# Graph layer with linear attention on one core: Q and V of twelve tiles beside G, and one run of steps for all gathered chunks

### What is the reference?

```python
Q = relu(x @ Wq + bq)
V = x @ Wv + bv
# _former(Q, V)
Q = relu(layer_norm(Q))
H = sum(Q, axis=1, keepdims=True) ** 2
H = pi / (2 * 2 * (max(H) - min(H))) * H
cosQ, sinQ = Q * cos(H), Q * sin(H)
att = cosQ @ (cosQ.T @ V) + sinQ @ (sinQ.T @ V)
norm = cosQ @ sum(cosQ, axis=0)[:, None] + sinQ @ sum(sinQ, axis=0)[:, None] + 1e-10
# _gcn: deg = number of edges into a node, dinv = rsqrt(deg)
gcn = segment_sum((x @ Wg)[src] * (dinv[src] * dinv[dst])[:, None], dst, N) + bg
y = relu(layer_norm(att / norm + gcn + V) * gamma + beta)
out = layer_norm(x + y)
```

### Which lines change?

Tiles of Q and V are now made in another place. For the last 12 tiles (37 to 48) they are made in the first phase, each right after its G, from the turned x that is still in SBUF: V in one PSUM bank, Q in another, each freed before the next tile's product; these tiles' turned x is no longer stored and loaded again. Their Q lies in the room of the first 12 node tiles, so tile t has number (t + 12) mod 49 in the order of Q. The other 37 tiles go on beside the chunks. The rounds and stages become one run of steps, one chunk a step (882), with tiles begun at fixed steps: Q/V every 6 steps, cos every 10/3, sin every 3, output every 7. The steps between stages also have a chunk each. The last output tile starts at step 872 and takes its graph sum straight from SBUF.

```diff
-    QV_STEPS, COS_STEPS, SIN_STEPS, OUT_STEPS = 3, 6, 6, 3
-    QV_LOOPS, COS_LOOPS, SIN_LOOPS = FULL // 3, FULL // 6, FULL // 6
-    OUT_LOOPS = FULL // 3
-    COS_SEQ = QV_LOOPS + 1
-    SIN_SEQ = COS_SEQ + COS_LOOPS
-    OUT_SEQ = SIN_SEQ + SIN_LOOPS
-    assert B == 4 and TAIL and FULL == 48 and OUT_SEQ + OUT_LOOPS == TILES
-    assert 3 * GROUP * HIST_TILES <= COLS and 3 * STAIRS * HIST_TILES <= D and CHUNKS + PER_TILE <= COLS and PER_TILE % RING == 0 == PER_TILE % HOT
+    FUSED = 12
+    QV_TILES = TILES - FUSED
+    QV_RING = 3
+    STEPS = TILES * PER_TILE
+    HEAD, DRAIN = 6 * QV_RING, 24
+    LAST_QV = 6 * (QV_TILES - 1 - QV_RING)
+    ANGLES = LAST_QV + 9
+    COS_AT = ANGLES + 7
+    COS_END = COS_AT + 10 * (TILES - 1) // 3 + 3
+    SIN_AT = COS_END + 6
+    SIN_END = SIN_AT + 3 * (TILES - 1) + 3
+    OUT_AT = SIN_END + 6
...
+        def qv_at(t):
+            return 6 * (t - QV_RING)
+
+        def cos_at(t):
+            return COS_AT + 10 * t // 3
+
+        def sin_at(t):
+            return SIN_AT + 3 * t
+
+        def out_at(n):
+            return OUT_AT + 7 * n
...
+        def v_slot(t):
+            return t % QV_RING if t < QV_TILES else 1 + nth(t) % 2
+
+        def v_stores_before(t):
+            return t // QV_RING + (v_slot(t) > 0) * (FUSED // 2) if t < QV_TILES else nth(t) // 2
+
+        def in_flight(begin, tiles, q):
+
+            for t in range(tiles):
+                if 0 <= q - begin(t) <= DRAIN:
+                    yield t, q - begin(t)
...
-                sp.wait_ge(s["q_summed"], freed(t, QV_STEPS))
+                sp.wait_ge(s["q_summed"], done(nth(FULL - QV_RING + j)) if t < QV_RING else freed(nth(t), QV_RING))
...
-                xt_store(t)
+                if t < QV_TILES:
+                    xt_store(t)
                 for n in range(pairs_until(t - 2), pairs_until(t - 1)):
                     table_store(n)
-            first_x_load(0)
-            first_x_load(1)
-            first_x_load(2)
+            for n in range(4):
+                sp.wait_ge(xt_stored[n], 16 * len(range(n, QV_TILES, 4)))
+            for t in range(QV_RING):
+                x_load(t, t)
...
+                if t - 4 < QV_TILES:
+                    act.wait_ge(xt_stored[t % 4], t // 4 * 16)
+                else:
+                    act.wait_ge(s["q_summed"], done(nth(t - 4)))
...
+            def v_keep(t):
+
+                slot = v_slot(t)
+                dve.wait_ge(v_stored[slot], v_stores_before(t) * 16)
+                dve.wait_ge(s["v_summed"], done(nth(t)))
+                dve.tensor_tensor(stage[:, 3 + slot, :], banks[2 + t % QV_RING if t < QV_TILES else 5][:, :], bias[:, 1, :],
+                                  ALU.add).then_inc(s["v_kept"], 1)
+
+            def q_bias(t):
+                dve.wait_ge(s["q_summed"], done(nth(t)))
+                dve.tensor_tensor(q_tile(t), banks[5 + t % QV_RING if t < QV_TILES else 0][:, :], bias[:, 0, :],
+                                  ALU.add).then_inc(s["q_biased"], 1)
...
+            def beside_g(u):
+                if QV_TILES <= u - 1 < TILES:
+                    v_keep(u - 1)
+                    q_bias(u - 1)
+                if QV_TILES <= u - 2 < TILES:
+                    q_variance(u - 2)
+                if QV_TILES <= u - 3 < TILES:
+                    q_factors(u - 3)
...
-                dve.wait_ge(oc_loaded[j], n // 4 * 16 + 16)
-                link(dve.scalar_tensor_tensor(z, banks[3 + 2 * slot][:, :], stats[:, 4 + slot, 4:5], z,
-                                              ALU.mult, ALU.add))
+                if n < FULL:
+                    dve.wait_ge(oc_loaded[j], n // 4 * 16 + 16)
+                else:
+                    dve.wait_ge(o_stored[j], n // 4 * 16)
+                    dve.wait_ge(s["gcn_combined"], done(n))
+                link(dve.scalar_tensor_tensor(z, banks[3 + 2 * slot][:, :], stats[:, 4 + slot, 4:5],
+                                              z if n < FULL else combine[:, 0:D], ALU.mult, ALU.add))
...
+            for q in range(-HEAD, STEPS + DRAIN):
+                seq, k = q // PER_TILE, q % PER_TILE
+                if 0 <= q < STEPS:
+                    if k == AHEAD:
+                        surplus = surplus_of(dve, seq)
+                    chunk(seq, k)
+                    if k == PER_TILE - 1:
+                        extra_chunks(seq, surplus)
+                    if k == 1 and seq > 0:
+                        combine_tile(seq - 1)
+                    if k == 16:
+                        add_own(seq)
+                if q == STEPS:
+                    combine_tile(FULL)
+                for t, at in in_flight(qv_at, QV_TILES, q):
+                    if at == 4:
+                        v_keep(t)
+                    if at == late(t, 7):
+                        q_bias(t)
+                    if at == late(t, 10):
+                        q_variance(t)
+                    if at == late(t, 13):
+                        q_factors(t)
+                if q == ANGLES:
+                    spread_extremes()
...
+            def qv_beside_g(t):
+                if t == QV_TILES:
+                    pe.wait_ge(s["raw_split"], 1 + 2 * B)
+                else:
+                    pe.wait_ge(s["v_kept"], done(nth(t) - 1))
+                x_product(banks[5], t % 4, range(B), 2).then_inc(s["v_summed"], 1)
+                if t > QV_TILES:
+                    pe.wait_ge(s["q_biased"], done(nth(t) - 1))
+                x_product(banks[0], t % 4, range(B), 0).then_inc(s["q_summed"], 1)
...
+                if t >= QV_TILES:
+                    qv_beside_g(t)
...
+            for q in range(-HEAD, STEPS + DRAIN):
+                seq, k = q // PER_TILE, q % PER_TILE
+                for t, at in in_flight(qv_at, QV_TILES, q):
+                    qv_step(t, at)
+                if q == ANGLES:
+                    turn_extremes()
+                if q == ANGLES + 1:
+                    spread_factor()
+                if q == COS_AT:
+                    m_begin(0)
+                for t, at in in_flight(cos_at, TILES, q):
+                    m_step(0, t, at)
+                if q == COS_END:
+                    turn_sums()
+                if q == SIN_AT:
+                    m_begin(1)
+                for t, at in in_flight(sin_at, TILES, q):
+                    m_step(1, t, at)
+                if q == SIN_END:
+                    o_turn(0, 0)
+                if q == OUT_AT:
+                    pe.wait_ge(s["moment_split"], 8)
+                for n, at in in_flight(out_at, TILES, q):
+                    out_step(n, at)
+                if q == 0:
+                    pe.wait_ge(s["q_biased"], done(FUSED - 1))
+                if 0 <= q < STEPS:
+                    if k == AHEAD:
+                        surplus = surplus_of(pe, seq)
+                    chunk(seq, k)
+                    if k == PER_TILE - 1:
+                        end_tile(seq, surplus)
```

More of the change, by code:

```diff
@@ L276, in chunk_number, with nth, q_tile, out_late @@
             return seq * PER_TILE + k
[L278 to L293, removed]
+        def nth(t):
+            return (t + FUSED) % TILES
+        def q_tile(t):
+            return tile_of(nodes, nth(t))
+        def qv_at(t):
[6 more added lines that the diff above has]
+            return OUT_AT + 7 * n
+        def out_late(n, at):
+            return at if n < FULL else at + max(0, STEPS - 8 - out_at(FULL))
+        def late(t, at):
+            return at - 2 - at // 3 if t == QV_TILES - 1 and at > 4 else at
+        def v_slot(t):
[6 more added lines that the diff above has]
+                    yield t, q - begin(t)
         @block.sync
@@ L385, in combine_load, with v_load, combined_load @@
                 sp.dma_start(combine[:, :], dram_rows(values, seq, P)).then_inc(s["combine_loaded"], 16)
[L388 to L411, removed]
-                sp.wait_ge(s["m_split"], freed(g, 2))
[L413 to L438, removed]
+            def v_load(g, t):
+                sp.wait_ge(s["m_split"], freed(g, 2))
+                sp.dma_start(stage[:, g % 2, :], dram_rows(values, t, P)).then_inc(mv_loaded[g % 2], 16)
+            def combined_load(n):
                 sp.wait_ge(o_stored[n % 4], n // 4 * 16)
@@ L621, in _ @@
                     pair_hi(n)
+                beside_g(t)
             for n in range(pairs_until(TILES - 1), TILES):
                 pair_hi(n)
+            for u in (TILES, TILES + 1, TILES + 2):
+                beside_g(u)
             def store_combined(seq):
[L627 to L634, removed]
@@ L665, in _, with m_round @@
[L665 to L675, removed]
+                act.wait_ge(s["gcn_combined"], done(seq))
+                act.dma_start(dram_rows(combined, seq, P), combine[:, 0:D]).then_inc(s["combined_stored"], 16)
+            def m_round(sweep, t):
+                g = t + sweep * TILES
+                slot = g % 2
@@ L745, in _ @@
-            o_round(0, 0)
-            out_round(0)
```

(267 more changed lines are left out.)

321 lines of the change are left out of this document (83 added, 238 removed).

### What did one profiled run look like?

The page is one execution under the profiler, slowest core; times in us unless marked ns, Lnnn a source line. Parts: engine busy times, 40 slices in busy tenths (PEclk is TensorE's granted clock), DMA queues, the critical chain, the costliest instruction groups (busy, mean ns, idle before and its releaser), DMA issues.

```text
span 1673.3 us, 24840 instructions
## 1 busy us (share of the span) xinstructions
PE 1529.7 (91%) x7715; PEld 1029.2 (62%) x7715; DVE 1114.9 (67%) x3259; ACT 624.5 (37%) x1419; POOL 922.9 (55%) x1019
## 2 busy tenths in 40 slices
PE   5788965799999999969999989999899999999995
PEld 3566743466666666636666656666577777777774
DVE  6999755366556655655555555666588888888785
ACT  5999776122222222222222222323233343433333
POOL 1000000576677777757767647777476666676660
PEclk9999987799999999979999989999899999999998
DMA  6444466899999999978888859989689888988883
GB/s 228 142 152 155 165 246 235 262 308 316 327 320 314 328 320 318 315 220 254 271 255 262 256 182 286 292 288 292 195 273 291 276 283 285 287 284 285 287 282 109
DMA packets 179573, 436.98 MB, mean 261 GB/s; under 512 B 24558, under 2 KB 26218, under 8 KB 179432
## 3 DMA queue, kind: packets, MB, share of 16 engines
q0 software_dynamic: 71120, 236.74, 45.7%
q1 hardware_dynamic: 87180, 160.05, 28.1%
q10 hardware_dynamic: 21132, 38.50, 6.0%
HBM read 357.97 MB, written 77.23 MB: 260 GB/s over the span
## 4 chain that ended last, share of the span: by engine, by line
PE 76%; DVE 2%; DMA 1%; ACT 0%; issue 0%; POOL 0%; DVEq 0%; POOLq 0%
PE bank L1234 16%; PE bank L1235 16%; PE bank L1236 16%; PE bank L1333 12%; PE bank L1335 11%; PE bank L1477 1%; PE bank L1275 1%; PE bank L1416 1%; PE bank L1413 1%; DMA gathered<-scaled_g,index_slots 0%; DVE stage L1108 0%; DVE weights L1112 0%; DMA bias<-in_L_gnn_beta 0%; ACT operands L717 0%; PE bank L1425 0%
## 5 line engine op out<-in xcount | busy, mean ns | idle before, releaser
L522 POOL DMA_INDIRECT gathered<-scaled_g,index_slots x882 | 885.9, 1004 | 397.0 <-PE bank L1335 220.6
L1234 PE MATMUL bank<-weights,operands 128*128 128x512 f32 x784 | 407.5, 520 | 13.8 <-issue 10.9
L958 DVE TENSOR_SCALAR one_hot<-tile_nodes,dst_slots,gathered 128x128 bf16<-128x128 f32 x882 | 278.7, 354 | 143.0 <-DMA gathered<-scaled_g,index_slots 128.2
L1333 PE MATMUL bank<-gathered,one_hot 128*128 128x512 f16 x882 | 346.3, 393 | 15.8 <-DVE one_hot L958 15.8
L1335 PE MATMUL bank<-gathered,one_hot 128*128 128x512 f16 x882 | 337.8, 383 | 0.0
L1235 PE MATMUL bank<-weights,operands 128*128 128x512 f32 x784 | 311.9, 398 | 0.0
L1236 PE MATMUL bank<-weights,operands 128*128 128x512 f32 x784 | 310.4, 396 | 0.0
L1333 PEld LDWEIGHTS bank<-gathered,one_hot 128*128 128x128 bf16 x882 | 84.7, 96 | 216.5 <-issue 148.6
L1234 PE MATMUL bank<-operands 128*128 128x512 f32 x392 | 198.9, 507 | 0.0
L1234 PEld LDWEIGHTS bank<-weights,operands 128*128 128x128 f32 x784 | 149.6, 191 | 80.2 <-issue 11.6
L507 POOL COPY dst_slots<-dst_cols 128x18 f32 x49 | 11.9, 242 | 308.4 <-issue 303.7
(11 more groups left out here) (217 smaller groups left out, 2241.8 us busy)
## 6 DMA issues: line engine op xcount, KB each, us to landing
turned_x<-operands SPq DMA_DIRECT2D x49, 512.0 KB, 3.6
operands<-turned_x SPq DMA_DIRECT2D x49, 512.0 KB, 6.5
stage<-values SPq DMA_DIRECT2D x98, 256.0 KB, 4.0
stage<-in_x SPq DMA_DIRECT2D x96, 256.0 KB, 3.1
gathered<-scaled_g,index_slots POOLq DMA_INDIRECT x882, 5.0
scaled_g<-pairs SPq DMA_DIRECT2D x49, 260.0 KB, 2.1
pairs<-scaled_g SPq DMA_DIRECT2D x49, 260.0 KB, 4.1
values<-stage ACTq DMA_DIRECT2D x49, 256.0 KB, 5.2
```

The lines of the kernel that those rows point to most:

```text
L522: pool.indirect_dma_start(out=plain(row_ring[k % RING]), out_offset=None, in_=table, in_offset=bass.IndirectOffsetOnAxis(ap=index_slots[:, ...
L958: dve.tensor_scalar(one_hot[:, k % HOT, :], tile_nodes[:, seq % 2, :], column(dst_slots, seq % 2 * PER_TILE + k), scale_of(row), ALU.is_eq ...
L1234: pe.matmul(out_ap, a_hi, b_hi, start=start and n == 0, stop=False, skip_group_check=True)
L1333: pe.matmul(gcn_banks[seq % 2][:, :], one_hot[:, k % HOT, :], hi, start=k == 0, stop=False, skip_group_check=True)
```

### How long did it take before?

| | us |
|---|---|
| median of 3 runs | 1677.33 (1675.4 to 1677.68) |
| the profiled execution | 1675.46 |
| its span in the profile | 1673.3 |
| PE busy | 1529.7 (91%) |
| DVE busy | 1114.9 (67%) |
| ACT busy | 624.5 (37%) |
| POOL busy | 922.9 (55%) |
| DMA, mean | 261 GB/s |

### Did it help?

Run time went down by 2.4%.

The changed kernel takes 1636.1 us (median of 8 executions, 1630.2 to 1639.8) against 1677.3 us before (8 executions): ratio 0.976, interval 0.974 to 0.977, 41 us less. The forecast was 65 us less.

The account below looks back on a forecast made before the run. Bounds: TensorE while chunks are gathered, stores of turned x late in G, chains of small steps at stage changes. Net 37 us for Q/V beside G, then 8, 12 and 8: 65 us less, 1612 us, range 1588 to 1640.

Parts of the forecast that it names:

- Q and V of 12 tiles leave the gathered part: Gathered part: 24 matmuls a tile, 0.228 us each, leave for 12 tiles; 66 us less.
- The G phase grows by 21 us: Last twelve G tiles: 8.9 instead of 7.2 us each, 21 us more, plus 8 us for bank hand-over and clock.
- The tile's price of 8.9 us: G phase: 3.4 us of matmuls at full clock plus 5.5 us for Q and V make 8.9 us a tile.
- The first loads of x no longer wait: Before the first Q/V product: three x loads skip the last store, removing most of a 10.9 us wait; 8 us less.
- the way to a slower kernel: G phase: single banks wait for adds, a tile takes 13 us or more, about 1685 us; chance of slower 0.04.
- Chunks between the stages: Stage changes: chunks fill waits of 7.4, 6.1 and 5.2 us and hold the clock up; 12 us less.
- A shorter end: Last 14 us without TensorE work: output tiles spread evenly leave about one tile's chain; 8 us less.

Follow-up runs that it names:

- the one run of steps alone: Changed kernel without Q/V tiles beside G (all 49 beside the chunks), cos every 3 steps, output every 6, first x loads waiting as before: 1647.8 us, ratio 0.983.

### Why was the prediction right or wrong?

The time lies in the forecast range (1588 to 1640 us), at its upper end, and the direction was right, but the gain was 41 us and not 65. **The main cause of the gain** is that TensorE, which does nearly all the work of the gathered part, stands still less: with the one run of steps alone the kernel took 1647.8 us, 29 us less than before, because its waits from the first chunk on fell from 39.6 to 17.7 us. About 16 of these 22 us were waits for gathers in two stretches where TensorE had chunks and little or no other work. Making Q and V of twelve tiles beside G, with the rest of the change, brought only 12 us more, since most of what it removed from the gathered part came back ahead of it.

- *Q and V of 12 tiles leave the gathered part: 66 us less.* The matmuls did leave. Against the kernel with the steps alone the gathered part is 47.1 us shorter (1259.8 against 1306.9). The difference has two items that the forecast lacked: 15 of the last output tile's 24 products, which that kernel still had behind its last chunk, now lie ahead of it (about 3 us by the same 0.228 us a matmul), and TensorE waits 13 us more for one-hots (28.0 against 15.2). 66 - 3 - 13 is 50, about 3 us more than measured.
- *The G phase grows by 21 us, with 8 us allowed for the hand-over of the banks.* **This is the step that failed.** The first chunk came 42.6 us later than before, where the sum had 21 (these 29, less 8 for the loads). The loads gave 9.6 us back, so tiles and hand-over took 52 us where the sum had 29. The tile's price of 8.9 us was right: where nothing waited, tiles in the changed kernel began 8.8 us apart. What was mis-sized is the hand-over, put at 8 us: 14.9 us of waits in six tiles, four of them followed by matmuls of 0.63 us instead of 0.40 us. The mechanism is the one I had named as the way to a slower kernel, single banks that wait for VectorE, but it needed neither a second bank nor less load on VectorE, which was busy 74 of 132 us, to go away. What made the waits was the order of its program: the add that frees the V bank stood behind an operation that waits for ScalarE, and ScalarE waited for stores of the table. With those adds put ahead of it, and nothing else changed, the kernel took 1616.7 us, 19.4 us less, and the first chunk came at 338.0 us, 22.8 us later than before, near the forecast's 21. The Trainium skill says in "PSUM — Partial Sum Buffer", section "Engine vs sequencer instructions", that the queues of ScalarE, VectorE and GpSimd are strict FIFO; the trace agrees, with an add that stood ready but unissued while VectorE idled 5.87 us. The Trainium skill's "Perfetto Trace Analysis", section "Optimization Strategy", reads a gap that repeats as a possible lack of buffers; here the repeating gap went from 14.9 to 1.0 us with one V bank as before, by order alone; no run here has a second bank.
- *The first loads of x no longer wait: 8 us less.* The wait of 10.9 us became 1.3 us. Right, about 9.6 us.
- *Chunks between the stages: 12 us less.* Too large for what it names, and saved by something it does not name. At the changes of stage the waits fell only from 23.8 to 17.7 us with the steps alone, 6 us. The chunks hide less there than they could: VectorE makes the weights from the moments in one block of 5.2 us, and with no one-hot made in it TensorE waited 5.9 us. I had looked only at the waits between stages and not at the first 18 chunks and the round of the last Q/V tile, which in the kernel before had few or no products between the chunks and ran at the pace of the gathers (in the first 16 us TensorE was busy 9 us at clock 0.71; with the steps alone 16 of 16). There 15.8 us of waits went. With about 4 us more that I put down to the clock, the run of steps gave 26 us up to the last chunk. That the time still lies in the range is partly luck: without the 14 us that the run of steps gave beyond this term's 12, the kernel would have taken about 1650 us, outside it.
- *A shorter end: 8 us less.* The stretch after the last chunk did shrink by 8.2 us, 24.9 to 16.7. But about 6 us of that is work that moved ahead of the last chunk, so that the net worth is about 2 us. A chain on VectorE and ScalarE of the last tile still ends the kernel, 16 us after TensorE's last matmul (before: 18 us).
- *Missing from the sum: the output stage.* VectorE's rows of wide adds now delay one-hots. TensorE idled 11.5 of 480 us in that stage, where the kernel before had nothing to wait for between 1200 and 1645 us. The steps as such are not to blame: with the steps alone, which keep an output tile every 6 chunks, TensorE was busy for all 425 us from 1175 to 1600 us. What differs in that stage is the spacing of 7: TensorE has less work per chunk, so it comes sooner for the next one-hot, while a row of wide adds is as long as before. VectorE as a whole is no busier (81% against 84% with the steps alone). That reading is argued from these traces; the spacing was not run alone. With one-hots made two steps earlier the kernel took 1627.1 us, 9.0 us less.

With both edits, the adds first and the one-hots ahead, it took 1608.1 us, close to the forecast of 1612 us, but not by the same sum: the steady supply of work gave about 16 us that the forecast did not have, and the stages, the last tile and the one-hots gave less than it had. What stays open is the clock's share of the 26 us, and the division of the 22 us of waits rests on where they lie in the traces, not on a run that has one part without the other.

### What carries over to other kernels?

When work is moved to where an engine is idle, price the new waits as well as the new work: follow the operation that frees its buffer through the program of the engine that issues it, and put it ahead of anything that waits for a third engine. When a gather has a rate of its own, spread the other work evenly over it; here two stretches of bare gathers cost 15.8 us of waits, and the three changes of stage 23.8 us. Where VectorE makes an operand for the busiest engine, try issuing it a few steps before the wide operations of its step, and look at what then stands behind it.

### What did the runs show of the hardware?

Nothing new in kind. One size was unexpected: taking away six waits of 0.4 to 4.0 us, 14.9 us in all (1.0 us stayed), brought the first chunk 19.8 us earlier. After the four waits of 2.3 to 4.0 us the next eight or so matmuls lasted 0.63 us, the lower of the clock's two levels (1.2 GHz), against 0.40 us at the higher (2.4 GHz); after those of 0.4 and 0.7 us they did not. The granted clock of the stretch from 209 to 341 us rose from 0.96 to 0.99 when the waits were gone.
